# Block-diagonal operands of q and v filled by DMAs inside SBUF, in an eight-core attention kernel

## What was changed

- A new tile `q_bd` holds q with two heads side by side in 64 rows: slot and rows are such that the product with 64 rows of k gives two heads' scores at once. ScalarE copies q out of PSUM as before, into `qT`; three DMAs inside SBUF a step copy it from there to `q_bd`, whose other half is zeroed once.
- Scores are 32 matmuls a step of 64 rows and 80 columns, without the wait between halves.
- Values: ScalarE writes one plain copy, `v_rows`; four DMAs inside SBUF a step move it, with its column of ones, to `v_bd`. The copies that set the ones in `v_bd` are gone.
- y is stored by one DMA of all 128 partitions a step, with the rows that are no tokens in it; the host drops them.
- x is loaded ahead for 8 steps; later loads are of 2 steps each and are issued from the loop, 6 steps ahead.
- All these DMAs are issued by the sync engine in one order: q of step n, v of n - 1, a load, y of n - 5.

```diff
 XB, VB, RB, YB = 4, 3, 4, 4
+EARLY, AHEAD = 8, 6
+Q_SLOT, Q_MOVED = (0, 1, 1, 0), 3 * 16
+V_MOVED = 4 * 16
...
-        size = min(left, max(1, sum(sizes)))
+        size = min(left, max(1, sum(sizes)) if sum(sizes) < EARLY else 2)
...
-        v_bd = sb("v_bd", [P, VB, STACKS, HEADS, MEMBERS, VW])
+        q_bd = sb("q_bd", [P, 2, 2, TOK])
+        v_rows = sb("v_rows", [P, VB, MEMBERS, STACKS // SIDES, HEADS, VW])
+        v_bd = sb("v_bd", [P, VB, MEMBERS, SIDES, STACKS // SIDES, HEADS, VW])
...
+            def spread_queries(n):
+                if n < 2:
+                    sp.wait_ge(q_cleared, n + 1)
+                else:
+                    sp.wait_ge(scores_made, n - 1)
+                sp.wait_ge(q_ready, n + 1)
+                for rows, slot in ((slice(0, QUAD), 0), (slice(QUAD, 3 * QUAD), 1), (slice(3 * QUAD, P), 0)):
+                    sp.dma_start(q_bd[rows, n % 2, slot], qT[rows, n % 2]).then_inc(q_moved[n % 2], 16)
+            def spread_values(n):
+                if n >= VB:
+                    sp.wait_ge(o_made, 2 * (n - VB + 1))
+                else:
+                    sp.wait_ge(v_cleared, n + 1)
+                sp.wait_ge(v_ready, n + 1)
+                for m in range(MEMBERS):
+                    for side in range(SIDES):
+                        sp.dma_start(v_bd[HALF * m:HALF * (m + 1), n % VB, m, side], v_rows[HALF * side:HALF * (side + 1), n % VB, m]).then_inc(v_moved[n % VB], 16)
+            def store(n):
                 sp.wait_ge(y_ready, n + 1)
-                for side in range(SIDES):
-                    sp.dma_start(out[n, side], y_rows[HALF * side:HALF * side + FIELDS, n % YB]).then_inc(y_stored[n % YB], 16)
+                sp.dma_start(out[n], y_rows[:, n % YB]).then_inc(y_stored[n % YB], 16)
+            for n in range(GROUPS):
+                if exists(n):
+                    spread_queries(n)
+                if exists(n - LAG_SCORES):
+                    spread_values(n - LAG_SCORES)
+                if n + AHEAD in FIRST and n + AHEAD >= EARLY:
+                    sp.wait_ge(q_ready, n + 1)
+                    load(FIRST.index(n + AHEAD))
+                if exists(n - LAG_STORE):
+                    store(n - LAG_STORE)
...
             def values_and_residual(n):        # ScalarE
                 act.wait_ge(vr_made, n + 1)
                 if n >= VB:
-                    act.wait_ge(o_made, 2 * (n - VB + 1))
-                for side in range(SIDES):
-                    for m in range(MEMBERS):
-                        nc.scalar.copy(v_bd[HALF * m:HALF * (m + 1), n % VB, side::SIDES, :, m, 0:DIM],
-                                       vr_bank[HALF * side:HALF * (side + 1), m::MEMBERS, 0:OUT].rearrange("k j (h d) -> k j h d", d=DIM)).then_inc(v_ready, 1)
+                    act.wait_ge(v_moved[n % VB], V_MOVED * (n // VB))
+                else:
+                    act.wait_ge(ones_set, 1)
+                nc.scalar.copy(v_rows[:, n % VB, :, :, :, 0:DIM].rearrange("k m j h d -> k j m h d"),
+                               vr_bank[:, :, 0:OUT].rearrange("k (j m) (h d) -> k j m h d", m=MEMBERS, d=DIM)).then_inc(v_ready, 1)
...
             def scores(n):                     # TensorE
-                pe.wait_ge(q_ready, n + 1)
+                pe.wait_ge(q_moved[n % 2], Q_MOVED * (n // 2 + 1))
                 pe.wait_ge(k_ready, n + 1)
-                for pair in range(HEADS // 2):
-                    if pair == 1:
-                        pe.wait_ge(first_heads_made, n + 1)
-                    for stack in range(STACKS):
-                        for m in range(MEMBERS):
-                            b = SIDES * (MEMBERS * (stack // SIDES) + m) + stack % SIDES
-                            for t in range(2):
-                                rows = slice(DIM * (2 * pair + t), DIM * (2 * pair + t + 1))
-                                at = FIELDS * (STACKS * pair + stack)
-                                mm = nc.tensor.matmul(s_buf[n % 2][HALF * m:HALF * m + FIELDS, t, at:at + FIELDS],
-                                                      kT[rows, n % 2, FIELDS * b:FIELDS * (b + 1)],
-                                                      qT[rows, n % 2, FIELDS * b:FIELDS * (b + 1)],
-                                                      start=(pair == 0 and stack == 0), stop=False, skip_group_check=True)
-                    if pair == 0:
-                        mm.then_inc(first_heads_made, 1)
+                for stack in range(STACKS):
+                    for m in range(MEMBERS):
+                        b = SIDES * (MEMBERS * (stack // SIDES) + m) + stack % SIDES
+                        for t in range(2):
+                            rows = slice(HALF * t, HALF * (t + 1))
+                            mm = nc.tensor.matmul(s_buf[n % 2][HALF * m:HALF * m + FIELDS, t, 2 * FIELDS * stack:2 * FIELDS * (stack + 1)],
+                                                  kT[rows, n % 2, FIELDS * b:FIELDS * (b + 1)],
+                                                  q_bd[rows, n % 2, :, FIELDS * b:FIELDS * (b + 1)],
+                                                  start=(stack == 0), stop=False, skip_group_check=True)
                 mm.then_inc(scores_made, 1)
...
             def attend(n):
-                pe.wait_ge(v_ready, V_PARTS * (n + 1))
+                pe.wait_ge(v_moved[n % VB], V_MOVED * (n // VB + 1))
```

More of the change, by code:

```diff
@@ L34 @@
 BIAS_HIGH, BIAS_LOW = HALF, HALF + QUAD
-C_PICK, C_REAL, C_MEMBER, C_ALL = 0, QUAD, QUAD + 1, QUAD + 1 + MEMBERS
+C_PICK, C_MEMBER, C_ALL = 0, QUAD, QUAD + MEMBERS
 XB, VB, RB, YB = 4, 3, 4, 4
+EARLY, AHEAD = 8, 6
+Q_SLOT, Q_MOVED = (0, 1, 1, 0), 3 * 16
+V_MOVED = 4 * 16
 def chunks_of(steps):
@@ L113, in attention_kernel @@
         v_cleared = sem("v_cleared")
-        sums_set = sem("sums_set")
+        ones_set = sem("ones_set")
         bias_made = sem("bias_made")
@@ L124, in attention_kernel @@
         k_made = sem("k_made")
+        q_cleared = sem("q_cleared")
         q_ready = sem("q_ready")
+        q_moved = [sem(f"q_moved{i}") for i in range(2)]
         k_ready = sem("k_ready")
-        first_heads_made = sem("first_heads_made")
         scores_made = sem("scores_made")
@@ L131, in attention_kernel @@
         v_ready = sem("v_ready")
+        v_moved = [sem(f"v_moved{i}") for i in range(VB)]
         m_parted = sem("m_parted")
@@ L149, in attention_kernel @@
         GROUPS = STEPS + LAG_STORE
-        V_PARTS = SIDES * MEMBERS
         LAST = STEPS - 1
@@ L186, in _ @@
             for c in range(1, len(CHUNKS)):
-                load(c)
-            for n in range(STEPS):
-                sp.wait_ge(y_ready, n + 1)
-                for side in range(SIDES):
-                    sp.dma_start(out[n, side], y_rows[HALF * side:HALF * side + FIELDS, n % YB]).then_inc(y_stored[n % YB], 16)
+                if FIRST[c] < EARLY:
+                    load(c)
+            def spread_queries(n):
[16 more added lines that the diff above has]
+            def store(n):
+                sp.wait_ge(y_ready, n + 1)
+                sp.dma_start(out[n], y_rows[:, n % YB]).then_inc(y_stored[n % YB], 16)
[9 more added lines that the diff above has]
+                    store(n - LAG_STORE)
             for buf in range(YB):
-                sp.wait_ge(y_stored[buf], 16 * SIDES * (STEPS // YB))
+                sp.wait_ge(y_stored[buf], 16 * (STEPS // YB))
         @block.gpsimd
@@ L234, in _ @@
                 pool.wait_ge(x_cleared, X_CLEARED * (buf + 1) + 1)
+            pool.memset(v_rows[:].rearrange("k b m j h v -> k (b m j h) v")[:, :, DIM:VW], 1.0).then_inc(ones_set, 1)
+            pool.wait_ge(ones_set, 1)
             pool.wait_ge(bias_made, 2)
@@ L241, in _ @@
             for buf in range(VB):
-                pool.memset(v_bd[:, buf].rearrange("k a h m v -> k (a h m v)"), 0.0).then_inc(v_cleared, 1)
+                pool.memset(v_bd[:, buf].rearrange("k m s j h v -> k (m s j h v)"), 0.0).then_inc(v_cleared, 1)
                 if buf == 0:
@@ L260, in queries @@
                 if n >= 2:
-                    act.wait_ge(scores_made, n - 1)
+                    act.wait_ge(q_moved[n % 2], Q_MOVED * (n // 2))
                 nc.scalar.copy(qT[:, n % 2], o_bank[:, 0, 0:TOK]).then_inc(q_ready, 1)
@@ L300, in relu @@
                 if n >= YB:
-                    act.wait_ge(y_stored[n % YB], 16 * SIDES * (n // YB))
+                    act.wait_ge(y_stored[n % YB], 16 * (n // YB))
                 if n < LAST:
@@ L310, in relu @@
                     done.then_inc(y_ready, 1)
+            act.wait_ge(zeroed, 1)
+            for buf in range(2):
+                nc.scalar.copy(q_bd[:, buf].rearrange("d s c -> d (s c)").rearrange("d (a c) -> d a c", c=HALF),
+                               zeros[:, 0:HALF].unsqueeze(1).to_broadcast([P, 2 * TOK // HALF, HALF])).then_inc(q_cleared, 1)
             act.wait_ge(w_loaded, 16)
@@ L322, in _ @@
                     queries(n)
[L323 to L326, removed]
```

(19 more changed lines are left out.)

## The program it belongs to

```python
B, F, E = 2048, 40, 64
H, D = 4, 32
q = (einsum('bfe,oe->bfo', x, Wq) + bq).reshape(B, F, H, D)
k = (einsum('bfe,oe->bfo', x, Wk) + bk).reshape(B, F, H, D)
v = (einsum('bfe,oe->bfo', x, Wv) + bv).reshape(B, F, H, D)
att = softmax(einsum('bfhd,bghd->bhfg', q, k) / sqrt(E), axis=-1)
out = einsum('bhfg,bghd->bfhd', att, v).reshape(B, F, H * D)
y = relu(out + einsum('bfe,oe->bfo', x, Wr) + br)
```

## The kernel as it stood

| | before |
|---|---|
| median of 3 runs | 158.26 us (156.57 to 161.02) |
| profiled execution: its time | 158.51 us |
| profiled execution: span of the slowest core (all cores) | 156.7 us (153.7 to 156.7) |
| PE busy | 139.4 us (89%) |
| PEld busy | 115.9 us (74%) |
| ScalarE (ACT) busy | 132.1 us (84%) |
| GpSimd (POOL) busy | 117.1 us (75%) |
| VectorE (DVE) busy | 112.5 us (72%) |
| DMA moved | 11.48 MB, mean 73 GB/s |
| chain that ended last, by engine | PE 79%, issue 6%, DVE 4%, POOL 3%, DMA 2%, ACT 2% |

### Profiler output for the unedited kernel

One profiled execution on the slowest core, in us unless ns is written; L12 is line 12 of the kernel. 1 busy time (PEld: TensorE's weight loads), 2 busy tenths in 40 slices (PEclk: granted clock), 3 DMA queues, 4 the chain that ended last, 5 costly groups with the idle time before them and its releaser, 6 DMA issues.

```text
span 156.7 us, 8536 instructions; the slowest of 8 cores (153.7 to 156.7 us)
## 1 busy us (share of the span) xinstructions
PE 139.4 (89%) x3531; PEld 115.9 (74%) x3531; DVE 112.5 (72%) x368; ACT 132.1 (84%) x363; POOL 117.1 (75%) x119
## 2 busy tenths in 40 slices
PE   7489739999999999999999999999999999997850
PEld 2187629888888888888888888888788888885740
DVE  4776616777777777777877777777777778776762
ACT  3438842899999999999999999999989999998681
POOL 7774642688888888888887888888877888856760
PEclk9968996999999999999999999999999999999999
DMA  1899940001110111110111111111111111111123
GB/s 63 221 286 332 350 198 9 6 6 42 48 46 25 66 45 48 41 48 30 36 34 42 46 46 46 48 46 44 46 46 46 40 39 35 33 42 46 48 90 121
DMA packets 4471, 11.48 MB, mean 73 GB/s; under 512 B 912, under 2 KB 1168, under 8 KB 4176
## 3 DMA queue, kind: packets, MB, share of 16 engines
q1 hardware_dynamic: 4432, 10.93, 21.2%
HBM read 5.69 MB, written 5.24 MB: 70 GB/s over the span
## 4 chain that ended last, share of the span: by engine, by line
PE 79%; issue 6%; DVE 4%; POOL 3%; DMA 2%; ACT 2%; POOLq 1%; SPq 0%; DVEq 0%
PE vr_bank L456 21%; PE o_bank L544 20%; PE s_buf L500 19%; PE o_bank L456 11%; PE s_buf L523 8%; DMA w_raw<-w_in 2%; POOL m_diag L214 2%; POOL y_sum L223 1%; DVE y_att L424 1%; POOLq L58 1%; ACT v_bd L273 1%; DVE w_high L368 1%; DVE s_buf L398 1%; DVE y_sum L432 1%; DVE w_first L372 0%
## 5 line engine op out<-in xcount | busy, mean ns | idle before, releaser
L214 POOL TENSOR_TENSOR m_diag<-m_split,ident 128x640 bf16<-128x640 bf16 x32 | 43.9, 1373 | 28.6 <-DVE m_split L413 28.6
L273 ACT COPY v_bd<-vr_bank 64x256 f32<-64x256 f32 x128 | 47.7, 372 | 3.6 <-PE vr_bank L456 1.2
L398 DVE TRANSPOSE_TENSOR_REDUCE s_buf<-s_buf 128x20 f32<-128x640 f32 x32 | 27.7, 865 | 20.6 <-PE s_buf L500 20.6
L223 POOL TENSOR_TENSOR y_sum<-res,y_att 128x512 f32<-128x512 f32 x31 | 39.6, 1279 | 2.6 <-DVE y_att L424 0.5
L500 PE MATMUL s_buf<-qT,kT 32*40 32x40 f32 x2048 | 33.4, 206 | 6.3 <-issue 2.5
L544 PE MATMUL o_bank<-v_bd,pT 128*40 128x66 f32 x1024 | 37.5, 226 | 1.6 <-ACT pT L297 0.8
L500 PEld LDWEIGHTS s_buf<-qT,kT 32*40 32x40 f32 x2048 | 25.7, 116 | 16.6 <-issue 8.5
L456 PE MATMUL vr_bank<-w_first,x_high 128*128 128x256 f32 x128 | 35.3, 307 | 0.9 <-ACT res L278 0.9
L544 PEld LDWEIGHTS o_bank<-v_bd,pT 128*40 128x40 f32 x1024 | 32.1, 119 | 4.0 <-issue 1.5
L456 PE MATMUL vr_bank<-w_second,x_low 128*128 128x256 f32 x128 | 32.6, 287 | 0.0
L424 DVE TENSOR_TENSOR y_att<-o_bank,r_sum 128x256 f32<-128x256 f32 x64 | 27.2, 425 | 4.3
(11 more groups left out here) (43 smaller groups left out, 120.0 us busy)
## 6 DMA issues: line engine op xcount, KB each, us to landing
y<-y_rows SPq DMA_DIRECT2D x64, 80.0 KB
x_raw<-xT_in SPq DMA_DIRECT2D x1, 2560.0 KB, 20.3
x_raw<-xT_in SPq DMA_DIRECT2D x1, 1280.0 KB, 12.3
x_raw<-xT_in SPq DMA_DIRECT2D x1, 640.0 KB, 7.8
x_raw<-xT_in SPq DMA_DIRECT2D x2, 160.0 KB, 4.5
x_raw<-xT_in SPq DMA_DIRECT2D x1, 320.0 KB, 6.7
w_raw<-w_in SPq DMA_DIRECT2D x1, 256.0 KB, 3.9
bias_raw<-bias_in SPq DMA_DIRECT2D x1, 160.0 KB, 3.0
```

The source lines that it names most:

```text
L214: pool.tensor_tensor(m_diag[:], m_split[:, n % 2].unsqueeze(2).to_broadcast([P, BLOCKS, QUAD]), ident[:].unsqueeze(1).to_broadcast([P, BLO ...
L223: pool.tensor_tensor(y_sum[:, n % 3], res[:, n % RB], y_att[:, n % 2], ALU.add).then_inc(sum_ready, 1)
L273: nc.scalar.copy(v_bd[HALF * m:HALF * (m + 1), n % VB, side::SIDES, :, m, 0:DIM], vr_bank[HALF * side:HALF * (side + 1), m::MEMBERS, 0:OUT ...
L398: nc.vector.tensor_reduce(m_part[n % 2].rearrange("k (t b) -> k t b", t=2), s_buf[n % 2][:, :, 0:TOK].rearrange("k t (b c) -> k t b c", c= ...
```

## Measured

The kernel became slower: 211.1 us median (209.9 to 211.5) against 159.0 us before; the ratio is 1.342, 95% interval 1.334 to 1.350 (ratios here leave out executions in which the cores of one die ran slower at a lower granted clock, so they differ a little from those of the medians). The profiled execution spans 209.0 us on its slowest core, 202.4 to 209.0 us over the eight.

A forecast was written before the change was run, and what follows sets the result against it. The prediction took TensorE's matmul chain to bound the kernel: steps falling from 4.17 to about 3.93 us over some 30 steps take 7 us off 158.3, start-up little changed, giving 151 us, range 144 to 162.

The forecast's parts named there:

- TensorE bounds the kernel before, by a pure chain of matmuls, 4.17 us a step.: Steady stretch before the change: the chain of waits is nothing but matmuls on TensorE, 4.17 us from step to step.
- The scores fall from 1.04 to about 0.8 us.: Score matmuls on TensorE: 32 larger ones without a wait inside take 0.80 us, 0.7 to 0.85 likelier, instead of 1.04.
- ScalarE loses three of four copies.: Value copies on ScalarE: three of 0.37 us go, 1.1 us a step, which only keeps ScalarE from binding.
- The q transfer lands in 3.0 to 4.5 us.: New transfer of q before the scores: after copy and issues, 3.0 to 4.5 us to land, judged by 160 KB loads.
- The forecast's slower outcome of 174 us: Transfers sharing rings with y, v and loads land in 4.5 us; step 4.7 us, end near 174 us; slower had chance 0.20.
- The sync queue itself has eight issues, 2.7 us, which fits.: Sync engine's DMA queue, each step: eight issues, priced at 0.33 us each for q, take 2.7 us and fit the step.
- the forecast gain: Steady steps: shorter scores cut the step from 4.17 to about 3.93 us, 7 us over some 30 steps.

## Afterwards

### Why the prediction was wrong

The forecast was 151 us, 144 to 162; measured are 211.1 us. The main cause: the sync engine's queue. It issues DMAs one after the other, and each took about 0.6 us of its time, where the forecast had 0.33. Seven small transfers, a y store and every second step a load came to 6.1 to 6.4 us a step, where TensorE needed 3.75. With the four value transfers left out after the first three steps the kernel took 163.0 us; with the four still issued, but an eighth of their bytes, it took 208.5 us, at almost the same total of data (20.55 and 21.55 MB). It is the issues, not the bytes. From 60 to 160 us the sync engine waited for another engine 2.0 us in all.

The steps one by one:

- *TensorE bounds the kernel before, by a pure chain of matmuls, 4.17 us a step.* This held; the pitch before was 4.16 us.
- *The scores fall from 1.04 to about 0.8 us.* This held: 0.76 us, and 3.67 us steps appeared wherever q was there in time.
- *ScalarE loses three of four copies.* This held in kind: one copy of 0.59 us is left, and ScalarE was busy 31 us less, 0.96 us a step. The forecast 1.1 us took the new copy, which is twice as wide, for one of the four.
- *The q transfer lands in 3.0 to 4.5 us.* Too long: the median was 2.1 to 2.3 us, the longest 3.9 us. The forecast's slower outcome of 174 us rested on this landing, so it, too, looked at the wrong part of the path.
- *"The sync queue itself has eight issues, 2.7 us, which fits."* This step failed. I took 0.33 us for an issue from the y stores of the kernel before, two stores of 40 partitions in a queue with nothing else to do. The sum also left out the loads. Measured were 0.54 us for the first transfer of a group of q or v, 0.59 to 0.61 us for each of the others and 0.58 us for a y store right behind them; a y store that started after a rest took 0.34 us again. Seven transfers at 0.6 us and a store are 4.9 us, with gaps 5.1, before any load. On top came a load of 0.58 us in the median every second step, 0.3 us a step, and the slow issues: between 40 and 150 us, 13 of 154 issues took over 0.9 us, and what they took beyond 0.6 us is some 12 us over 18 steps, 0.7 us a step. That is 6.1 us, and the pitch, the mean distance from one step to the next, was 6.08 us. A nearer price was in the trace: the loads and constants at the start of the kernel before took 0.42 to 0.58 us each.

That it is the sum of the queue and not one of its parts showed when they were undone. With the value part alone undone (four DMAs a step beside the loads) the kernel took 162.4 us, with the query part alone undone (five) 164.3 us; each part alone costs 3 to 4% (for the value part the interval of the ratio is 1.008 to 1.054), both together 34%. One queue that is below the pace of TensorE hides its time; above it every further issue adds to the step in full: (211 - 163) us over 29 steps is 1.7 us for the 2.46 us of the four value issues; the rest fits what had been slack, as in the run without value transfers the queue rested 32 us of the 106 between 40 and 146 us, 1.3 us a step. Moving the three q issues to ScalarE's queue gave only 199.0 us: ScalarE stood still for 1.80 us a step while it issued, and its own round became the limit, 5.15 us without a slow issue and 5.62 us a step in the mean. The Trainium skill ("DMA: Bandwidth & Descriptors", section "Issuing engines are not separate DMA queues") says that issuing from several engines saves only the sequencer's time for issuing, "which is usually small relative to the DMA itself". The first half fits: with q's issues on the other queue, its transfers landed no sooner, 2.4 and 2.9 us after their issue in the median. The second does not here: a transfer landed 2.1 us after its issue, but several were under way at once, while the issues of 0.6 us came one after the other.

Where the forecast gain went is shown in part. With the queue relieved of v, the steps that wait for nothing took 3.67 us, but the mean was 4.22 us. The way of q has little slack at that pace: three issues of 1.8 us and about 2 us of landing have to fit before the next scores. With x loaded wholly at the start as well, so that no load stood in the loop, the mean was still 4.14 us. There, 13 waits before the scores were longer than 0.3 us, and each ended 0.09 us after the last transfer of q had landed; six had a slow issue in them, and in six others the last transfer landed 3.0 to 3.7 us after its issue in place of 1.9. So the landing that the forecast allowed for did occur, but in single transfers. The slow issues coincide with packets that load instructions, as the traces show (116 of 117 slow issues, 213 of 1336 others); why, and whether they can be avoided, was not tried.

TensorE's clock was 0.90 of full speed from 60 to 160 us, with blocks behind a long wait slower: behind a wait of 3.13 us, attention took 1.78 us at a granted clock of 0.58, in place of 1.05 us at 1.00. It was 1.00 between 60 and 120 us in the run without value transfers, where no wait of the scores was longer than 1.4 us, which fits that it follows from the idle time. What it adds by itself was not separated; while the sync queue binds, a slower TensorE has idle time to take it from.

### What to carry to other kernels

Add up each queue as an engine of its own: the number of DMAs a step times the issue time of one, plus the loads and stores that stand in it, and compare the sum with the step; take the issue time from DMAs that follow each other closely, not from a store issued after a rest. Splitting one copy of an engine into several small transfers trades its time for the time of a queue, and byte counts and busy shares of the DMA engines (here about one half) don't show that. A small transfer on the critical path should not stand behind large loads in the same queue (here q landed up to 15.1 us after its issue that way), so loads have to be paced when such transfers come in. A queue that is planned full also needs room for slow issues: here they added 0.7 us a step.

### What the runs showed of the hardware

- An issue from the sync engine took 0.6 us when issues follow closely, whether it moved 66 KB or 8.2 KB, and 32 or 64 partitions. It took 0.34 us for a store of 128 partitions after a rest, and about the same 0.6 us from ScalarE's queue.
- Single issues took 0.3 to 2 us longer, on both queues. In the kernel after, 22 issues from 12 us on took over 0.9 us, in the median 9 us apart; with the query part alone undone, whose trace has more instruction packets (28 in place of 20), it was 26, in the median 4.6 us apart. A packet of an instruction queue started during or in the 0.7 us before 116 of 117 such issues over all traces, and 213 of the 1336 others. The mechanism is open.
- Transfers inside SBUF of 40 to 80 KB landed 1.8 us after their issue at the earliest, 2.1 in the median in the kernel after, and up to 15.1 us after it behind 5 MB of loads.
- The scores with 64 rows and 80 columns took 0.69 to 0.76 us for 32 matmuls, the same columns in all as 64 matmuls of 32 rows and 40 columns with a wait in the middle, 1.04 us. No run separates the wait from the shape.
